# More PSUM banks, one-hot buffers and row buffers in a relational graph convolution

**Profiler page.** The page is one execution under the profiler, slowest core; times in us unless marked ns, Lnnn a source line. Parts: engine busy times, 40 slices in busy tenths (PEclk is TensorE's granted clock), DMA queues, the critical chain, the costliest instruction groups (busy, mean ns, idle before and its releaser), DMA issues.

```text
span 2189.0 us, 37407 instructions
## 1 busy us (share of the span) xinstructions
PE 1942.2 (89%) x12868; PEld 1775.9 (81%) x12868; DVE 1222.4 (56%) x2779; ACT 1479.6 (68%) x1647; POOL 1574.3 (72%) x1581
## 2 busy tenths in 40 slices
PE   0799999999999999999999999999999989999994
PEld 0588888888888888888888888888888888888884
DVE  6474564564564565564474565565565465465425
ACT  1477767667667767767667766767767767767754
POOL 1577777777777777777777777777777777777740
PEclk9999999999999999999999999999999999999997
DMA  6554444444444444444444444444444444444451
GB/s 221 129 154 103 107 100 102 106 100 106 107 99 103 110 99 102 107 99 102 108 99 104 111 97 102 108 99 104 107 103 102 102 100 102 104 97 102 102 124 60
DMA packets 246736, 234.99 MB, mean 107 GB/s; under 512 B 27082, under 2 KB 241780, under 8 KB 245908
## 3 DMA queue, kind: packets, MB, share of 16 engines
q0 software_dynamic: 225072, 204.97, 41.9%
q1 hardware_dynamic: 21475, 27.60, 4.0%
HBM read 219.66 MB, written 12.80 MB: 106 GB/s over the span
## 4 chain that ended last, share of the span: by engine, by line
POOL 32%; PE 30%; DMA 23%; issue 12%; DVE 2%; ACT 1%; SPq 0%; ACTq 0%; DVEq 0%; POOLq 0%
POOL xg L438 32%; DMA xg<-xtab,srcT 22%; PE ps L506 12%; PE tb L531 12%; PE ps L512 4%; PE tb L493 1%; ACT agg L669 1%; PE tb L494 1%; DVE bst L982 0%; DVE same L743 0%; PE ps L591 0%; DVE both L757 0%; PE ps L592 0%; DVE agg L695 0%; ACT xT L614 0%
## 5 line engine op out<-in xcount | busy, mean ns | idle before, releaser
L438 POOL DMA_INDIRECT xg<-xtab,srcT x1563 | 1570.2, 1005 | 536.4 <-issue 407.4
L606 ACT ACTIVATE agg<-ps 128x390 f32 (+1 forms) x1563 | 1440.6, 924 | 651.0 <-PE ps L512 544.6
L812 DVE TENSOR_SCALAR onehot<-iota,segT,vT 128x456 fp32r<-128x456 f32 x1563 | 824.3, 532 | 848.2 <-PE ps L512 791.6
L531 PE MATMUL tb<-agg,wsb 128*128 128x144 f32 x6370 | 1133.2, 304 | 1.4 <-issue 1.4
L506 PE MATMUL ps<-onehot,xg 128*128 128x390 f32 (+1 forms) x3126 | 977.6, 395 | 161.5 <-DMA xg<-xtab,srcT 144.1
L531 PEld LDWEIGHTS tb<-agg,wsb 128*128 128x128 f32 x6370 | 868.3, 191 | 1.4 <-issue 1.4
L506 PEld LDWEIGHTS ps<-onehot,xg 128*128 128x128 f32 x3126 | 477.1, 189 | 311.9 <-DMA xg<-xtab,srcT 266.6
L512 PEld LDWEIGHTS ps<-onehot,xg 128*128 128x128 f32 x2930 | 540.3, 189 | 3.9
L512 PE MATMUL ps<-onehot,xg 128*128 128x66 f32 x2930 | 448.8, 235 | 0.0
L743 DVE TENSOR_TENSOR same<-rel 128x1536 bf16<-128x1536 f16 x104 | 99.0, 955 | 0.0
L757 DVE TENSOR_TENSOR both<-both 128x1024 bf16<-128x1024 bf16 x156 | 74.1, 475 | 3.7
(11 more groups left out here) (107 smaller groups left out, 332.4 us busy)
## 6 DMA issues: line engine op xcount, KB each, us to landing
xg<-xtab,srcT POOLq DMA_INDIRECT x1563, 2.8
xtab<-agg SPq DMA_DIRECT2D x4, 1536.0 KB
hinit<-H SPq DMA_DIRECT2D x1, 3125.0 KB, 10.8
agg<-in_x_dram SPq DMA_DIRECT2D x4, 768.0 KB, 7.3
out_dram<-agg SPq DMA_DIRECT2D x6, 448.0 KB, 3.0
dsth<-in_dst_dram SPq DMA_DIRECT2D x23, 64.0 KB
eth<-in_edge_type_dram SPq DMA_DIRECT2D x23, 64.0 KB
srcr<-in_src_dram SPq DMA_DIRECT2D x12, 64.0 KB
```

What stands on the lines that cost most here:

```text
L438: pool.indirect_dma_start(out=xg[c % RING][:], out_offset=None, in_=xtab.bitcast(F32R), in_offset=bass.IndirectOffsetOnAxis(ap=srcT[t % 2] ...
L531: ins = nc.tensor.matmul(o, wsb[:, r * F:(r + 1) * F], pair_rhs(p, r), start=(r == 0), stop=(r == R - 1))
L606: nc.scalar.activation(agg_group(g)[:, bass.ds(off, n), :], ps[c % 4][:, 0:n * R].rearrange("f (n r) -> f n r", r=R), ACT.Copy).then_inc(e ...
L812: nc.vector.tensor_scalar(onehot[o][:], iota[:, 0:OW], segT[t % 2][:, k:k + 1], vT[t % 2][:, k:k + 1], ALU.is_equal, ALU.mult).then_inc(oh ...
```

**Old kernel.**

| | before |
|---|---|
| median of 3 runs | 2196.35 us (2191.49 to 2201.51) |
| profiled execution, its own time | 2190.7 us |
| its span | 2189.0 us |
| mean granted TensorE clock | 0.99 of full speed |
| PE busy | 1942.2 us (89%) |
| DVE busy | 1222.4 us (56%) |
| ACT busy | 1479.6 us (68%) |
| POOL busy | 1574.3 us (72%) |

**Computes.**

```python
seg = dst * R + edge_type
sums = segment_sum(x[src], seg, N * R).reshape(N, R, F_in)
cnt = segment_sum(ones, seg, N * R).reshape(N, R, 1)
agg = sums / maximum(cnt, 1.0)
h = einsum('nri,rio->no', agg, W_rel) + x @ W_root + bias + x @ W_res + b_res
h = relu((h - h.mean(0)) * rsqrt(h.var(0) + EPS) * gamma + beta)
return layernorm(x + h)
```

**Modification.** The sums of the chunks rotate over six PSUM banks instead of four, the one-hots over ten buffers instead of six, and the gathered rows over 18 buffers instead of 16. The bank `prep` is gone: the columns and offsets of the next tile now go through `tb[0]`, one of the two banks of the relation products. TensorE therefore waits, before it turns the columns, until VectorE has added the pair that used that bank, and before the next pair that uses it until the offsets are read out. The steps that prepare the next tile stand at later chunks (76 for 72 on TensorE; 84 for 82 and 94 for 96 on VectorE). The one-hot instruction itself is not edited: it reads one row of 456 column numbers in both versions. GpSimd's wait before every fourth gather is counted from the ring's size.

```diff
...
 WIN = 72
 HALO = 64
 SB = 16
-RING = 16
-NOH = 6
+RING = 18
+NOH = 10
+NPS = 6
 CMAX = 12
-PE_ROWS = 72
+DVE_W = 64
+PE_ROWS = 76
+DVE_COLS = 84
 PE_OFFS = 86
+DVE_OFFS = 94
 SCALE = 27720.0
 EPS = 1e-5
 CLAMPED = "the offsets are clamped to the aggregation region when they are made"
...
         gxT = move
         goh = xT
 
-        ps = [pb(f"ps{i}", [P, 512], F32) for i in range(4)]
+        ps = [pb(f"ps{i}", [P, 512], F32) for i in range(NPS)]
         tb = [pb(f"tb{i}", [P, 512], F32) for i in range(2)]
-        prep = pb("prep", [P, 512], F32)
         last_banks = [ps[0], ps[1], ps[2], ps[3], tb[0], tb[1]]
+        turn = tb[0]
+        TURN_PAIR = PE_ROWS // (2 * GC)
+        assert TURN_PAIR % 2 == 0 and TC % (4 * GC) == 0 and DVE_OFFS // (2 * GC) == TURN_PAIR
+        assert TC == 8 * GC and PE_ROWS % (2 * GC) > 10
+
+        def pair_of_turn(t):
+            return (t - 1) * TC // (2 * GC) + TURN_PAIR
 
         rows_in = sem("rows_in")
         x_in = [sem(f"x_in{s}") for s in range(5)]
...
                 t, k = c // TC, c % TC
                 if k == 0:
                     pool.wait_ge(colsT_rdy, t + 1)
-                if c % 4 == 0 and c >= RING:
+                if c >= RING and (c - RING) % 4 == 0:
                     pool.wait_ge(agg_ps, min(c + 3, NCH - 1) - RING + 2)
                 pool.indirect_dma_start(
                     out=xg[c % RING][:], out_offset=None, in_=xtab.bitcast(F32R),
...
                 pe.wait_ge(rows_rdy, t + 1)
                 if t >= 1:
                     pe.wait_ge(offs_rdy, t)
-                nc.tensor.transpose(prep[:, 0:P], vrow[:], ident[:])
-                nc.tensor.transpose(prep[:, P:2 * P], segr[:], ident[:])
-                nc.tensor.transpose(prep[:, 2 * P:3 * P], srcf[:], ident[:])
-                nc.tensor.matmul(prep[:, 3 * P:3 * P + 1], sel[:], tc(T_B), start=True, stop=True).then_inc(turn_ps, 1)
+                    pe.wait_ge(h_add, 2 * (pair_of_turn(t) - 1))
+                nc.tensor.transpose(turn[:, 0:P], vrow[:], ident[:])
+                nc.tensor.transpose(turn[:, P:2 * P], segr[:], ident[:])
+                nc.tensor.transpose(turn[:, 2 * P:3 * P], srcf[:], ident[:])
+                nc.tensor.matmul(turn[:, 3 * P:3 * P + 1], sel[:], tc(T_B), start=True, stop=True).then_inc(turn_ps, 1)
 
             def turn_offsets(t):
                 pe.wait_ge(offc_rdy, t + 1)
-                nc.tensor.matmul(prep[0:1, 0:P], tc(T_OFF2), ident[:], start=True, stop=True)
-                nc.tensor.matmul(prep[0:1, P:P + GT], tc(T_B), self_[:], start=True, stop=True)
-                nc.tensor.matmul(prep[:, 2 * P:2 * P + GT], lastm[:], sell[t == NTL - 1][:], start=True,
+                nc.tensor.matmul(turn[0:1, 0:P], tc(T_OFF2), ident[:], start=True, stop=True)
+                nc.tensor.matmul(turn[0:1, P:P + GT], tc(T_B), self_[:], start=True, stop=True)
+                nc.tensor.matmul(turn[:, 2 * P:2 * P + GT], lastm[:], sell[t == NTL - 1][:], start=True,
                                  stop=True).then_inc(off_ps, 1)
 
             def root_transpose(b):
                 n = 4 if b < NROOT - 1 else 1
                 if b == 0:
+                    pe.wait_ge(offs_rdy, 1)
                     for q in range(5):
                         pe.wait_ge(x_in[q], 16)
                 else:
...
                 s, o = c % RING, c % NOH
                 pe.wait_ge(gath[s], 16 * (c // RING + 1))
                 pe.wait_ge(oh_rdy, c + 1)
-                if c >= 4:
-                    pe.wait_ge(evac, c - 3)
+                if c >= NPS:
+                    pe.wait_ge(evac, c - NPS + 1)
                 w = OW if last_of_group(c) else W6
                 carried = c % GC > 0
                 for part in range(2):
                     rows = xg[s][:, part * F:(part + 1) * F]
-                    ins = nc.tensor.matmul(ps[c % 4][:, 0:w], rows, onehot[o][:, 0:w], start=(part == 0),
+                    ins = nc.tensor.matmul(ps[c % NPS][:, 0:w], rows, onehot[o][:, 0:w], start=(part == 0),
                                            stop=(part == 1 and not carried))
                 if carried:
                     s, o = (c - 1) % RING, (c - 1) % NOH
                     for part in range(2):
                         rows = xg[s][:, part * F:(part + 1) * F]
-                        ins = nc.tensor.matmul(ps[c % 4][:, 0:R + 1], rows, onehot[o][:, W6:W6 + R + 1], start=False,
+                        ins = nc.tensor.matmul(ps[c % NPS][:, 0:R + 1], rows, onehot[o][:, W6:W6 + R + 1], start=False,
                                                stop=(part == 1))
                 ins.then_inc(agg_ps, 1)
 
...
                         pe.wait_ge(root_h, NROOT)
                     if p >= 2:
                         pe.wait_ge(h_add, 2 * (p - 1))
+                    for t in range(1, NTL):
+                        if p == pair_of_turn(t):
+                            pe.wait_ge(offs_rdy, t + 1)
                 o = tb[p % 2][:, 0:2 * WIN].rearrange("o (g n) -> o g n", g=2)
                 for r in range(lo, hi):
                     ins = nc.tensor.matmul(o, wsb[:, r * F:(r + 1) * F], pair_rhs(p, r), start=(r == 0), stop=(r == R - 1))
...
                     if k == PE_OFFS:
                         turn_offsets(t + 1)
             pe.wait_ge(bad_rdy, 1)
-            nc.tensor.matmul(prep[0:1, 0:1], col(BAD), ones[:, 0:1], start=True, stop=True).then_inc(bad_ps, 1)
+            pe.wait_ge(h_add, 2 * (NPAIR - 2))
+            nc.tensor.matmul(tb[(NPAIR - 1) % 2][0:1, 0:1], col(BAD), ones[:, 0:1], start=True, stop=True).then_inc(bad_ps, 1)
 
             def fast():
                 transform(NPAIR - 1, 0, R)
...
                 if c % (2 * GC) == 0 and p >= 2:
                     act.wait_ge(trans_ps, p - 1)
                 nc.scalar.activation(agg_group(g)[:, bass.ds(off, n), :],
-                                     ps[c % 4][:, 0:n * R].rearrange("f (n r) -> f n r", r=R), ACT.Copy).then_inc(evac, 1)
+                                     ps[c % NPS][:, 0:n * R].rearrange("f (n r) -> f n r", r=R), ACT.Copy).then_inc(evac, 1)
 
             def root_copy(b):
                 n = 4 if b < NROOT - 1 else 1
...
                 dve.wait_ge(turn_ps, t + 1)
                 if t >= 2:
                     dve.wait_ge(agg_ps, TC * (t - 1))
-                nc.vector.tensor_copy(vT[s][:], prep[:, 0:P])
-                nc.vector.tensor_copy(segT[s][:], prep[:, P:2 * P])
-                nc.vector.tensor_copy(srcT[s][:], prep[:, 2 * P:3 * P]).then_inc(colsT_rdy, 1)
-                at = step(nc.vector.tensor_copy(tc(T_BG), prep[:, 3 * P:3 * P + 1]))
+                nc.vector.tensor_copy(vT[s][:], turn[:, 0:P])
+                nc.vector.tensor_copy(segT[s][:], turn[:, P:2 * P])
+                nc.vector.tensor_copy(srcT[s][:], turn[:, 2 * P:3 * P]).then_inc(colsT_rdy, 1)
+                at = step(nc.vector.tensor_copy(tc(T_BG), turn[:, 3 * P:3 * P + 1]))
                 dve.wait_ge(dstep, at)
                 nc.vector.tensor_tensor(tc(T_OFF), tc(T_B), tc(T_BG), ALU.subtract)
                 at = step(nc.vector.tensor_tensor(tc(T_LASTG), tc(T_LAST), tc(T_BG), ALU.subtract))
...
                 dve.wait_ge(off_ps, t + 1)
                 if t >= 2:
                     dve.wait_ge(evac, TC * (t - 1))
-                nc.vector.tensor_copy(offrow[s][:], prep[0:1, 0:P])
-                nc.vector.tensor_copy(brow[0:1, lo:hi], prep[0:1, P:P + GT])
-                nc.vector.tensor_copy(lastg[:, lo:hi], prep[:, 2 * P:2 * P + GT])
-                nc.vector.tensor_scalar(flags[:, 2 * NTL + lo:2 * NTL + hi], prep[:, 2 * P:2 * P + GT], float(WIN - 1),
+                nc.vector.tensor_copy(offrow[s][:], turn[0:1, 0:P])
+                nc.vector.tensor_copy(brow[0:1, lo:hi], turn[0:1, P:P + GT])
+                nc.vector.tensor_copy(lastg[:, lo:hi], turn[:, 2 * P:2 * P + GT])
+                nc.vector.tensor_scalar(flags[:, 2 * NTL + lo:2 * NTL + hi], turn[:, 2 * P:2 * P + GT], float(WIN - 1),
                                         None, ALU.is_gt).then_inc(offs_rdy, 1)
 
             def one_hot(c):
...
                             at = pair_up(q, at)
                         else:
                             at = sum_up(q, at)
-                    if k == 64:
+                    if k == DVE_W:
                         weights(t + 1, at, low_at)
-                    if k == 82:
+                    if k == DVE_COLS:
                         columns_of(t + 1)
-                    if k == 96:
+                    if k == DVE_OFFS:
                         offsets_of(t + 1)
                 if c == NCH - GC:
                     dve.wait_ge(offs_rdy, NTL)
...
                     dve.wait_ge(dstep, at)
                     nc.vector.tensor_scalar(col(BAD), tcol[:, 10:11], 0.0, None, ALU.is_gt).then_inc(bad_rdy, 1)
             dve.wait_ge(bad_ps, 1)
-            nc.vector.tensor_copy(flag[:], prep[0:1, 0:1]).then_inc(flag_rdy, 1)
```

(1 more changed line is left out.)

**Outcome.** The kernel now needs 0.71% more time.

The changed kernel takes 2210.71 us (median of 10 runs, 2207.4 to 2217.21) against 2195.8 us for the kernel before in the same comparison: ratio 1.0071, 95% interval [1.0053, 1.0088]. It is slower by 0.7%, about 15 us. The profiled execution has a span of 2212.8 us against 2189.0 us, 23.8 us more.

A forecast was written before the change was run, and what follows sets the result against it. The prediction took GpSimd, issuing one indirect gather per chunk, to bound the kernel where the change acts. It took 3 us, saved by more row buffers in the opening, from 2196 us: near 2193 us, range 2174 to 2212 us.

The forecast's parts named there:

- The bound: Between 300 and 2112 us, GpSimd issuing one gather per chunk sets the pace: gathers and gaps fill 1810.7 of 1812 us.
- The banks and the row buffers: Six banks free almost nothing (eviction waits 0.4 us); 18 row buffers let GpSimd do nothing earlier between 300 and 2112 us.
- The gain forecast from the opening: At the start GpSimd really waits, 15.5 us; two more row buffers save at least 2.6 us, perhaps 5 us.
- ten buffers hide nothing: One-hot ring: TensorE's aggregation products wait for a one-hot only once, 1.5 us, so ten buffers hide nothing.
- The sum: Whole kernel: 2196 us less 3 us, near 2193 us.
- The rival: VectorE's one-hots, up to ten chunks ahead, lengthen GpSimd's gathers: a fifth more of 103 us, 2214 us; slower 0.16.

**Why the prediction was wrong.**

The forecast was no change, 2193 us, with a range of 2174 to 2212 us. The measured time is 2210.71 us: inside the range by 1.3 us, but slower than the kernel before by more than the uncertainty.

**The bound was read rightly.** The prediction said that GpSimd, issuing one gather per chunk, sets the pace of the chunk loop, and that it never waits for a row buffer after the opening. Gathers and their 0.3 us gaps fill 1834 us of 1834 us after the change too.

**The banks and the row buffers were judged rightly.** The prediction said that these rings have slack and bring almost nothing by being deeper. Waits for evictions, 0.4 us before, disappeared, and the changed kernel with only the one-hot ring put back to six took 2190.76 us, ratio 0.9974 [0.9953, 0.9995]. With 16 row buffers instead of 18 the changed kernel took 2214.45 us, ratio 1.0074 [1.0051, 1.0097] to the kernel before, against 1.0071 with 18. The gain forecast from the opening, 3 us, showed as 2.1 us less waiting there (20.0 instead of 22.1 us; with 16 row buffers it was 22.1 us again).

**The step that failed is "ten buffers hide nothing", taken to mean that they change nothing.** The sum put the growth of the gathers at nothing. Ten buffers hide nothing, but a ring's depth also sets when its producer runs. The main cause of the loss is the one-hot ring of ten: put back to six alone, it gave 2190.76 us, ratio 0.9974 [0.9953, 0.9995], and ten in the kernel before, with nothing else changed, gave 2206.6 us, ratio 1.0055 [1.0035, 1.0075]. The time went into the gathers: 1594.9 us instead of 1570.2 us busy, 24.7 us for a span that is 23.8 us longer, at an unchanged minimum of 0.936 us. A gather that starts while VectorE is in the middle of an instruction is held up until that one ends: one that began 0.20 us after a one-hot's start took 1.14 us, while all 129 gathers beside which VectorE did nothing took 0.936 to 0.942 us. With ten buffers 548 of 1408 gathers started in the middle of such an instruction, with six in the kernel before 485.

**Half of the mechanism is a new wait on VectorE.** Ten chunks ahead, VectorE reaches the first of the two sums of a pair of relation products before TensorE has finished them. It waited 174.3 us there instead of 14.8 us (48 times instead of once), and then made up for it with one-hots back to back: 324 starts within 0.75 us of the one before, instead of 150. With the sums four chunks later in its stream, the wait was 14.7 us, such starts 161, and the time 2201.25 us, ratio 1.0031 [1.0014, 1.0049]. That gave back 0.4 of the 0.7%, and 10.7 of the 24.7 us of gather time.

**The other 0.3% is located, but not explained.** With the sums moved, 521 gathers were still met instead of 485 before. Of the time that gathers lost beside VectorE, 59.7 instead of 54.3 us then stood at one-hots, and 39.8 instead of 30.6 us at the comparisons of neighbouring edges, which VectorE also does and which are longer. So most of this half lies with the comparisons. They are not needed for a loss: without them ten buffers still cost 2174.59 - 2155.01 = 19.6 us over six, as with them (20.0 us). But with ten buffers VectorE's wait (165.8 us) was there too, so these two runs do not tell how much is the wait's. Why instructions of VectorE that run at the greater lead start more often just before a gather, even without the wait, was not isolated. Nor was what the other parts of the change bring together, about 0.3% by the run with six one-hot buffers.

**The rival was named and priced, but given too little weight.** The prediction's way to a slower kernel was that the time in lengthened gathers (103 us by its sum) grows by a fifth, because VectorE works beside them, to 2214 us. By the same reckoning over the whole program, (1.005 - 0.936) x 1563 = 108 us before became (1.020 - 0.936) x 1563 = 131 us, a fifth more. It got a chance of 16% because nothing in the rows it used said which way the meetings would go. The timeline of the kernel before would have shown the meetings themselves, and the position of the sums (chunk 6 of a pair, with VectorE then ten ahead) the new wait: one-hot 6 may be made once TensorE has finished chunk 6 - 9 = -3 of the pair, over two chunks before the products that the sum needs are through; with six buffers it was chunk 6 - 5 = 1, after them.

**What to carry to other kernels.**

A buffer that no one waits for is not free to deepen: the producer runs earlier, and where its instructions and those of the bounding engine exclude each other, its rhythm is part of the bound. Before a ring is made deeper, list what else stands in the producer's stream at a fixed chunk, and ask whether it is ready when the producer comes there that much sooner. And compare minimum, median and mean of the bounding instruction: a mean above the median, here 1.005 against 0.941 us, was time in which another engine held it up.

**What the runs showed of the hardware.**

An indirect gather on GpSimd and a one-hot on VectorE excluded each other for part of the gather, in both directions. When the one-hot was first, the gather ended about 0.82 us after the one-hot did (started at 1055.46, one-hot over at 1055.78, gather over at 1056.60); an undisturbed gather takes 0.94 us, so it needs what it waits for about 0.12 us after its start. When the gather was near enough behind (0.14 us), it kept its 0.94 us and the one-hot took 0.57 instead of 0.52 us. For another part of the gather the two did not exclude each other: of the pairs in the traces, a one-hot that started up to 0.25 us into a gather left it below 0.96 us and kept its own 0.52 us. The comparisons and pairings of 0.95 and 1.23 us, instructions with two inputs of 16-bit values, held gathers up in the same way, one of them to 1.91 us; that one had begun only 0.13 us ahead, and why it, unlike the one-hot, did not give way is not shown. TensorE's granted clock had no part in it: it was 1.00, the upper level of 2.4 GHz, in the chunk loop before and after.

The Trainium skill, on the page "SBUF — State Buffer" in the section "Who interferes with whom", says that VectorE and GpSimd share one pair of ports under an exclusive lock, and, of VectorE's two-port modes, that whoever comes second waits for the whole instruction of the first. The trace agrees for a gather that comes second: it ends 0.82 us after the one-hot is over. It does not agree for the one-hot at 1054.07, which started first, was lengthened all the same, and ended 0.43 us into a gather of 0.94 us. The page also says that an instruction of VectorE with at most one input in SBUF, outside the two-port modes, does not contend. The one-hot reads one row of 456 float32 and two columns of one value, and its 517 ns are 1.13 ns for each of the 456 columns; it did contend. Whether it ran in such a mode, and what of it takes the port, was not tried.
